# Transposing the quantised hidden state inside the gate/up loop, and streaming the down weight through a ring of half-width slots

## The diff under test

The transposes of the hidden state and their copies move from the down loop to the end of each chunk of the gate/up loop, and go to a resident tile `hqT`; the quantised chunk goes to a single staging tile `hqs`. Silu writes straight to `h32`, and `sg32` is gone. The down projection runs over the two halves of the output columns instead of over pairs of token tiles: each step loads a 128 x 512 slot of a two-slot ring, alternately from the GpSimd and the ScalarE queue, and has four matmuls, one for each token tile.

```diff
-        wd_ch = [fsb(f"f1_wd{i}", [128, D]) for i in range(2)]
+        hqT = fsb("f1_hqT", [128, 4, 22, 128]); s_hqT = Buf()
+        hqs = fsb("f1_hqs", [128, 4, 512]); s_hqs = Buf()
+        NWDR = 2
+        wdr = fsb("f1_wdr", [128, NWDR, 512])
+        s_wdr = [Buf() for _ in range(NWDR)]
...
-        hq_tm = fsb("f1_hqtm", [128, 4, I_FFN]); s_hqic = [Buf() for _ in range(6)]
-        sg32 = [fsb("f1_sg0", [128, 512], F32)]
-        hql = [fsb(f"f1_hql{i}", [128, 128]) for i in range(2)]
...
-                    b.rw("scalar", lambda s, w=w, ph=ph, pg=pg: s.activation(
-                        out=sg32[ph][:, 0:w], in_=pa[pg][:, 0:w], func=AF.Silu),
-                        reads=[s_pa[pg]], writes=[s_sg[ph]])
+                    b.rw("scalar", lambda s, w=w, tt=tt, pg=pg: s.activation(
+                        out=h32[:, tt, 0:w], in_=pa[pg][:, 0:w], func=AF.Silu),
+                        reads=[s_pa[pg]], writes=[s_h32])
...
                 quant_batch(h32[:, :, 0:w].rearrange("p a (n k) -> p a n k", k=16), [s_h32],
-                            hq_tm[:, :, i0:i0 + w].rearrange("p a (n k) -> p a n k", k=16),
-                            [s_hqic[ic]], 4, w // 16)
+                            hqs[:, :, 0:w].rearrange("p a (n k) -> p a n k", k=16),
+                            [s_hqs], 4, w // 16)
+                cc0 = i0 // 128
+                for tt in range(4):
+                    for j in range(w // 128):
+                        pc = (tt * (w // 128) + j) % 2
+                        b.rw("tensor", lambda e, tt=tt, j=j, pc=pc: e.transpose(
+                            out=pt[pc][:], in_=hqs[:, tt, j * 128:(j + 1) * 128], identity=ident[:]),
+                            reads=[s_hqs, s_ident], writes=[s_pt[pc]])
+                        b.rw("scalar", lambda s, tt=tt, cc=cc0 + j, pc=pc: s.copy(
+                            out=hqT[:, tt, cc], in_=pt[pc][:]),
+                            reads=[s_pt[pc]], writes=[s_hqT])
             if st + 1 < 8:
                 emit_xquant(st + 1)
-            for pair in range(2):
-                for cc in range(22):
-                    b.dma_rw("gpsimd", wd_ch[pw][:], d_wdq[cc], writes=[s_wd[pw]])
...
+            for o in range(2):
+                def wd_dma(cc, o=o):
+                    b.dma_rw("gpsimd" if cc % 2 == 0 else "scalar",
+                             wdr[:, cc % NWDR],
+                             d_wdq[cc, :, o * 512:(o + 1) * 512],
+                             writes=[s_wdr[cc % NWDR]])
+                for cc in range(NWDR):
+                    wd_dma(cc)
                 for cc in range(22):
+                    sl = cc % NWDR
+                    for tt in range(4):
+                        b.rw("tensor", lambda e, cc=cc, tt=tt, sl=sl: e.matmul(
+                            out=pa[tt][:], lhsT=hqT[:, tt, cc], rhs=wdr[:, sl],
+                            start=(cc == 0), stop=(cc == 21)),
+                            reads=[s_hqT, s_wdr[sl]], writes=[s_pa[tt]])
+                    if cc + NWDR < 22:
+                        wd_dma(cc + NWDR)
+                for tt in range(4):
                     t = 4 * st + tt
+                    b.rw("vector", lambda v, t=t, tt=tt, o=o: v.scalar_tensor_tensor(
+                        out=stream[:, t, o * 512:(o + 1) * 512], in0=pa[tt][:],
+                        scalar=0.5, in1=stream[:, t, o * 512:(o + 1) * 512],
+                        op0=ALU.mult, op1=ALU.add),
+                        reads=[s_pa[tt], s_stream[t]], writes=[s_stream[t]])
```

More of the change, by code:

```diff
@@ L827, in emit_ffn1 @@
         wu_ch = [fsb(f"f1_wu{i}", [128, NC_DC, 512]) for i in range(2)]
-        wd_ch = [fsb(f"f1_wd{i}", [128, D]) for i in range(2)]
-        s_wg = [Buf(), Buf()]; s_wu = [Buf(), Buf()]; s_wd = [Buf(), Buf()]
+        hqT = fsb("f1_hqT", [128, 4, 22, 128]); s_hqT = Buf()
[3 more added lines that the diff above has]
+        s_wdr = [Buf() for _ in range(NWDR)]
+        s_wg = [Buf(), Buf()]; s_wu = [Buf(), Buf()]
         xq_fm = fsb("f1_xqfm", [128, NC_DC, 512]); s_xqfm = Buf()
-        hq_tm = fsb("f1_hqtm", [128, 4, I_FFN]); s_hqic = [Buf() for _ in range(6)]
         xh32 = fsb("f1_xh", [128, 2, D], F32); s_xh = Buf()
@@ L835, in emit_ffn1 @@
         h32 = fsb("f1_h32", [128, 4, 512], F32); s_h32 = Buf()
-        sg32 = [fsb("f1_sg0", [128, 512], F32)]
-        s_sg = [Buf()]
         v16 = fsb("f1_v16", [128, 2048], FP16); s_v16 = Buf()
@@ L845, in emit_ffn1 @@
         rscls = fsb("f1_rscls", [128, 128], F32); s_rscls = Buf()
-        hql = [fsb(f"f1_hql{i}", [128, 128]) for i in range(2)]
-        s_hql = [Buf(), Buf()]
         def quant_batch(src4, s_src, dst4, s_dst, A, N):
@@ L943, in emit_ffn1 @@
                             reads=[s_xqfm, s_wu[pw]], writes=[s_pa[pu]])
-                    b.rw("scalar", lambda s, w=w, ph=ph, pg=pg: s.activation(
-                        out=sg32[ph][:, 0:w], in_=pa[pg][:, 0:w], func=AF.Silu),
-                        reads=[s_pa[pg]], writes=[s_sg[ph]])
-                    b.rw("vector", lambda v, w=w, tt=tt, ph=ph, pu=pu: v.tensor_tensor(
+                    b.rw("scalar", lambda s, w=w, tt=tt, pg=pg: s.activation(
+                        out=h32[:, tt, 0:w], in_=pa[pg][:, 0:w], func=AF.Silu),
+                        reads=[s_pa[pg]], writes=[s_h32])
@@ L948, in emit_ffn1 @@
+                    b.rw("vector", lambda v, w=w, tt=tt, pu=pu: v.tensor_tensor(
                         out=h32[:, tt, 0:w],
-                        in0=sg32[ph][:, 0:w], in1=pa[pu][:, 0:w], op=ALU.mult),
-                        reads=[s_sg[ph], s_pa[pu]], writes=[s_h32])
+                        in0=h32[:, tt, 0:w], in1=pa[pu][:, 0:w], op=ALU.mult),
+                        reads=[s_h32, s_pa[pu]], writes=[s_h32])
                 quant_batch(h32[:, :, 0:w].rearrange("p a (n k) -> p a n k", k=16), [s_h32],
-                            hq_tm[:, :, i0:i0 + w].rearrange("p a (n k) -> p a n k", k=16),
-                            [s_hqic[ic]], 4, w // 16)
+                            hqs[:, :, 0:w].rearrange("p a (n k) -> p a n k", k=16),
+                            [s_hqs], 4, w // 16)
@@ L954, in emit_ffn1 @@
             if st + 1 < 8:
                 emit_xquant(st + 1)
-            for pair in range(2):
-                for cc in range(22):
-                    pw = cc % 2
-                    b.dma_rw("gpsimd", wd_ch[pw][:], d_wdq[cc], writes=[s_wd[pw]])
[L960 to L976, removed]
-                    t = 4 * st + tt
[L978 to L983, removed]
```

## The computation

```python
def fp4_quant_dequant(x):            # blocks of 16 along the last dim
    xb = x.reshape(shape[:-1] + (shape[-1] // BLOCK, BLOCK))
    scale = jnp.max(jnp.abs(xb), axis=-1, keepdims=True) / 6.0
    scale = jnp.maximum(scale, jnp.float32(1e-12))
    xn = xb / scale
    idx = jnp.searchsorted(_MID, jnp.abs(xn))
    q = _GRID[idx] * jnp.sign(xn) * scale
    return q.reshape(shape)
def fp4_linear(x, w):
    return jnp.einsum('bsk,nk->bsn', fp4_quant_dequant(x), fp4_quant_dequant(w))
# x: 4096 x 1024 per core, w_gate, w_up: 2816 x 1024, w_down: 1024 x 2816
gate = fp4_linear(x, w_gate)
y = fp4_linear(x, w_up)
h = jax.nn.silu(gate) * y
return fp4_linear(h, w_down)
```

## Where the time went without the edit

| | |
|---|---|
| time, median of 3 (lowest to highest) | 12537.58 us (12533.06 to 12558.45) |
| profiled execution: time, span of its slowest core | 12513.84 us, 12512.3 us |
| busy share PE / DVE / ACT / POOL | 44% / 44% / 20% / 6% |
| down matmuls (L970) | 2816, busy 1419.7 us, idle before them 1170.4 us |
| up matmuls (L940) | 3072, busy 794.0 us, idle before them 1021.0 us |
| granted TensorE clock, 10010 to 10200 us (gate/up) | 0.72 |
| granted TensorE clock, 10200 to 10350 us (down) | 0.50 |

### One profiled run, no edit

One profiled execution on the slowest core, in us unless ns is written; L12 is line 12 of the kernel. 1 busy time (PEld: TensorE's weight loads), 2 busy tenths in 40 slices (PEclk: granted clock), 3 DMA queues, 4 the chain that ended last, 5 costly groups with the idle time before them and its releaser, 6 DMA issues.

```text
span 12512.3 us, 99876 instructions; the slowest of 8 cores (12493.4 to 12512.3 us)
## 1 busy us (share of the span) xinstructions
PE 5528.6 (44%) x20952; PEld 2031.6 (16%) x20952; DVE 5516.3 (44%) x10372; ACT 2541.5 (20%) x7476; POOL 765.6 (6%) x1315
## 2 busy tenths in 40 slices
PE   0424444444220111555555563764443555555653
PEld 0101111111110000212222220221111222222211
DVE  3444444444555556444544433332225455454441
ACT  0213333333221111111111111333332111111110
POOL 1000000000002221000000000000000000000001
PEclk9985555555555555666666665776666666666665
DMA  1010000000001110222222222000000222222222
GB/s 56 0 41 1 1 1 1 1 1 1 0 21 43 43 53 30 67 74 67 68 68 68 68 60 60 1 19 7 1 1 16 70 68 67 68 67 68 68 68 89
DMA packets 299393, 490.98 MB, mean 39 GB/s; under 512 B 26609, under 2 KB 223217, under 8 KB 297788
## 3 DMA queue, kind: packets, MB, share of 16 engines
q1 hardware_dynamic: 225596, 282.66, 7.2%
q0 software_dynamic: 73216, 201.93, 5.7%
HBM read 450.41 MB, written 34.08 MB: 39 GB/s over the span
## 4 chain that ended last, share of the span: by engine, by line
PE 34%; DVE 27%; issue 17%; ACT 11%; DMA 8%; DVEq 1%; POOL 1%; ACTq 1%; POOLq 0%; SPq 0%; PEldq 0%
PE pa L970 11%; PE pa L940 4%; ACT f_hql_q L967 3%; PE pa L935 2%; PE pa L557 2%; DVE f_v_q L863 2%; DVE f_mxs_q L852 2%; DVE f_qb_q L878 2%; DVE f_qb_q L887 2%; PE pa L1042 1%; ACT l_out L1149 1%; DMA wdq<-wq_tst 1%; PE pt L964 1%; DMA wuq<-wq_tst 1%; DMA wgq<-wq_tst 1%
## 5 line engine op out<-in xcount | busy, mean ns | idle before, releaser
L970 PE MATMUL pa<-f_wd_q,f_hql_q 128*128 128x512 bf16 x2816 | 1419.7, 606 | 1170.4 <-ACT f_hql_q L967 1127.4
L940 PE MATMUL pa<-f_wu_q,f_xqfm_q 128*128 128x512 bf16 (+1 forms) x3072 | 794.0, 409 | 1021.0 <-DVE f_h_q L947 1021.0
L979 DVE SCALAR_TENSOR_TENSOR stream<-pa,stream 128x512 bf16<-128x512 f32 x128 | 88.6, 692 | 1958.5 <-PE pa L970 1951.9
L94 POOL DMA_DIRECT2D f_wd_q<-wdq x704 | 391.5, 556 | 7136.1 <-PE pt L964 4928.9
L967 ACT COPY f_hql_q<-pt 128x128 bf16<-128x128 bf16 x1408 | 372.8, 265 | 2067.9 <-PE pt L964 2067.9
L935 PE MATMUL pa<-f_wg_q,f_xqfm_q 128*128 128x512 bf16 (+1 forms) x3072 | 728.4, 384 | 12.1 <-ACT f_xqfm_q L919 12.1
L944 ACT ACTIVATE f_sg_q<-pa 128x512 f32<-128x512 f32 (+1 forms) x384 | 215.6, 561 | 2206.4 <-DVE f_h_q L947 1514.7
L947 DVE TENSOR_TENSOR f_h_q<-f_sg_q,pa 128x512 f32<-128x512 f32 (+1 forms) x384 | 246.5, 642 | 870.1 <-PE pa L940 780.3
L940 PEld LDWEIGHTS pa<-f_wu_q,f_xqfm_q 128*128 128x128 bf16 x3072 | 323.1, 107 | 1423.4 <-issue 1177.2
L970 PEld LDWEIGHTS pa<-f_wd_q,f_hql_q 128*128 128x128 bf16 x2816 | 198.0, 105 | 1950.6 <-issue 1948.8
L964 PE MATMUL pt<-ident,f_hqtm_q 128*128 128x128 bf16 x1408 | 435.8, 310 | 0.0
(11 more groups left out here) (242 smaller groups left out, 10387.8 us busy)
## 6 DMA issues: line engine op xcount, KB each, us to landing
f_wd_q<-wdq POOLq DMA_DIRECT2D x704, 256.0 KB, 2.9
f_wg_q<-wgq SPq DMA_DIRECT2D x80, 1024.0 KB
f_wu_q<-wuq SPq DMA_DIRECT2D x80, 1024.0 KB
stage<-x SPq DMA_DIRECT2D x32, 512.0 KB
out<-stage SPq DMA_DIRECT2D x32, 512.0 KB
wq_st<-f_wg SPq DMA_DIRECT2D x22, 512.0 KB
wq_st<-f_wu SPq DMA_DIRECT2D x22, 512.0 KB
wq_st<-f_wd SPq DMA_DIRECT2D x8, 1408.0 KB
```

Of the source, the lines that this page charges most:

```text
L94: self.ops[qeng].append(lambda e, o=out, i=in_, s=sem: e.dma_start(out=o, in_=i).then_inc(s, 16))
L940: b.rw("tensor", lambda e, c=c, tt=tt, w=w, pw=pw, pu=pu: e.matmul(out=pa[pu][:, 0:w], lhsT=xq_fm[:, c, tt * 128:(tt + 1) * 128], rhs=wu_c ...
L970: b.rw("tensor", lambda e, cc=cc, k=k, o=o, pw=pw: e.matmul(out=pa[2 * k + o][:], lhsT=hql[k][:], rhs=wd_ch[pw][:, o * 512:(o + 1) * 512], ...
```

## Expected

VectorE bounded gate/up before; afterwards quantisation, transposes and fill run serially. Per super-tile 239 + 14 + 103 = 356 us against 326, +30, about 500 us in all with the last ones' smaller stalls: 13030 us, range 12730 to 13320.

## Measured

The edit cost 2.4% of the run time.

The changed kernel took 12841.27 us, median of 8 (12836.95 to 12893.85), against 12535.32 us for the kernel before, measured beside it: ratio 1.0244, 95% interval 1.0224 to 1.0264. It is 306 us slower, and the time lies inside the range that was given.

A forecast was written before the change was run, and what follows sets the result against it.

The forecast's parts named there:

- A chunk of 43.2 us in place of 28.35: Gate/up loop: 18.87 us quantisation, 16 transposes (6.6 us, about 0.9 us hand-over) and 16.8 us PSUM fill, one after another.
- The 0.9 us of hand-over: Gate/up loop, each chunk: estimated hand-over added to the 16 transposes' 6.6 us.
- The last chunk's quantisation and transposes exposed ahead of the down part: End of gate/up: the half-wide last chunk's work is no longer hidden; the part ends about 239 us after its start.
- A stall near 14 us on ScalarE's queue after the change: Start of the down part: ScalarE issues the odd loads only behind the x-hats, adding 14 us per super-tile.
- A down step of 2.4 us, from two slots' round trip: Down part: 0.5 us hand-over, some 2.3 us landing, 1.9 us matmuls per slot's cycle; 43 steps, 103 us.
- the forecast of +30: Whole super-tile: 356 us after the change against 326 us before, +30 us each.
- The landing: Down part: a ring load was taken to land in some 2.3 us, against 2.9 us for twice the bytes.
- the hand-over of 0.5 us: Down part: 0.5 us of hand-over in each cycle of a ring slot.
- The four matmuls: Down part, each step: four matmuls taken as 1.9 us at the low clock, two in 1.01 us.
- Faster only if a step came to 1.4 us: Down part: full clock and loads landing in about 1.5 us would give about 12350 us; chance of faster 0.09.

## Afterwards

### Why the prediction was right, and where its size was off

The FFN of layer 1 takes 16 super-tiles of 512 tokens, each with six chunks of the gate and up products and then a down part of 44 steps. The forecast was 13030 us (+495); the measurement 12841 us (+306). The main cause of the slowdown is the lost look-ahead of TensorE in the gate/up loop: the moved transposes need the quantised chunk and stand in program order ahead of the next chunk's matmuls, so the 18.9 us of quantisation and the fill of PSUM, which ran over each other, now follow each other. That is shown from both sides. In the kernel before, one such transpose per chunk, 25.5 us of work in all, raised the time from 12578.4 us, its median in that comparison, to 13194.1 us; in the changed kernel, the same transposes emitted one chunk later lowered it to 11763.0 us. The down part gave back less than the chunks lost: 49.2 us per super-tile against 69.3.

- **A chunk of 43.2 us in place of 28.35: right.** A full chunk averages 42.6 us after (27.8 before), and the chunks of a super-tile cost 205.0 us, 69.3 more. The bare wait makes 41 us of that; the other 28 fit the remaining transposes. The 0.9 us of hand-over in the forecast was hardly there: the first transpose began 0.15 us after the quantisation ended (10294.90 against 10294.75).
- **The last chunk's quantisation and transposes exposed ahead of the down part: right.** TensorE stood 11.48 us before the last transposes of a super-tile. It cost little against before, since the down part there had its own stall: TensorE waited 20.41 us for a copy that ScalarE kept behind an x-hat.
- **A stall near 14 us on ScalarE's queue after the change: right in kind, a little high.** The second down step began 12.1 us after the first (10506.88 against 10494.81), and with all loads issued from GpSimd the wait was gone and the kernel took 12724.4 us.
- **A down step of 2.4 us, from two slots' round trip: right mechanism, mis-sized, and this is the term that was off.** Forty-three steps took 95 us (10506.88 to 10602.1), 2.2 us each and not 2.4, which is 8 us per super-tile of the 10 by which the forecast of +30 exceeded the measured +20.1 (359.5 against 339.4 us). The landing was as estimated, 2.2 and 2.5 us against 2.3, and so was the hand-over of 0.5 us, for which the forecast had no row: the first step's matmuls end at 10496.68 and the load into their slot is issued at 10497.22. The four matmuls were not: they were taken as 1.9 us, at the low clock that the old down part shows, 0.50. The granted clock in the new one was 0.77, and four of them kept TensorE busy for 1.34 us on the mean (946.2 us for 2816). With that the cycle is 0.54 + 2.35 + 1.34 = 4.2 us, 2.1 per step. With a ring of four slots the step fell to about 1.2 us and the kernel to 12233.0 us, so the round trip did set it.
- **Faster only if a step came to 1.4 us: borne out.** In the changed kernel neither did the loads land in 1.5 us nor was the full clock granted throughout. The four-slot ring brought the step under 1.4 us by another way, and its time, 12233 us, was faster than before in spite of the serial chunks. What the forecast did not name is the other way to be faster, to keep the overlap: with the transposes one chunk later and the two-slot ring as it is, the kernel took 11763 us.

The Trainium skill, on the page "DMA: Bandwidth & Descriptors", section "Anatomy of one DMA — SWDGE (gpsimd) path", gives for one transfer about 2.0 us plus its bytes at 436 GB/s, an estimate of 2.3 us for 128 KB and 2.6 us for 256 KB. By that page, halving a load saves little time; the traces agree: from GpSimd the 128 KB load landed in 2.5 us and the 256 KB load before in 2.9 us, by the median.

### What to carry to other kernels

Ask of every instruction that is moved into a loop not only what it costs but what it waits for, and what stands behind it in its engine's program order: one 0.27 us transpose per chunk that needed the end of a VectorE batch cost 41 us per super-tile, and sixteen per chunk, emitted one chunk later, cost under 1 us. For a ring of loads, estimate the step as the round trip (hand-over, landing, consumption) over the number of slots, as long as that is more than the engine's own work per slot: two slots gave 2.2 us, four gave 1.2 us, which is near the four matmuls themselves (0.95 us at full clock, half of the 1.89 us for eight). Where the loads are small and the work per slot is short, try more slots first; here a tile that is idle in that stage lent them. A load issued from a compute engine's queue waits for what this engine waits for: here TensorE waited 10.2 us for the first load on ScalarE's queue, and with all loads on GpSimd's queue the kernel took 12724.4 us instead of 12841.3. So the first loads of a stage belong on a queue with nothing ahead of them.

### What the runs showed of the hardware

The granted clock of TensorE in a down part did not follow its busy share. Before, the engine was busy 43.74 of 70.00 us (62%) in pairs of matmuls with idle gaps mostly of 0.56 and 0.66 us, and the clock was 0.50 (1.2 GHz). After the change it was busy 24.50 of 44.00 us (56%) in runs of eight with gaps of 1.4 to 2.6 us, and the mean was 0.77, between the two levels. But busy time is itself longer at the low clock. Counted in matmuls of 512 columns, the three down parts stand in the order of their clocks: 79 in 70 us before (1.1 per us, with 39 transposes between them) at 0.50, 77 in 44 us after (1.75 per us) at 0.77, and 86 in 24 us with four slots (3.6 per us) at 0.94. Whether the amount of work or its grouping decides, no run here separates. A forecast that takes the clock of the old loop for the new one is uncertain by that much.

The slow start after the wait was no new price: a stop of 12 us already brought it. In the kernel before:

```profile
10074.37 3.57 PE L940 MATMUL pa<-f_wu_q,f_xqfm_q 128*128 128x512 bf16 x8 [11.95 <-DVE f_h_q L947]
...
10077.73 2.67 PE L935 MATMUL pa<-f_wg_q,f_xqfm_q 128*128 128x512 bf16 x8
...
10080.25 1.89 PE L940 MATMUL pa<-f_wu_q,f_xqfm_q 128*128 128x512 bf16 x8
```

Over the 64 such starts of full chunks in each trace, the first eight matmuls took 3.52 us on the mean and the second eight 2.18 in the kernel before, against 1.89 later on. In the changed kernel they took 3.46 and 2.28, and with one transpose per chunk added to the kernel before 3.48 and 2.54. Of the lost time per chunk the starts are at most 0.4 us.
